# Expert blocks loaded as 128-byte pieces and turned on VectorE, and attention maxima over 2048 values

### What does this kernel compute?

```python
xn = layernorm(x)
scores = einsum('bqhd,bkhd->hbqk', Q, K)
attn = softmax(scores, axis=1)                    # over b, the 32 sequences
heads = einsum('hbqk,bkhd->bqhd', attn, V)
# layer 0: out[t] = relu(xn[t] @ w1[e].T + b1[e]) @ w2[e].T + b2[e],  e = argmax of the gate
# layer 1: the same with silu and no bias, the two best experts, weighted by a softmax of their gates
```

### Which lines change?

In the attention stage the groups hold 16 sequences (a group's maximum goes over 128 x 2048 values), so there are two groups a unit, and pA is one buffer of four PSUM banks. In the expert stages a block comes in as four DMAs, each of 32 columns, that place the four 32 x 32 squares of those columns side by side on 32 partitions (pieces of 128 bytes); two are issued on SyncE's queue, two on ScalarE's, six blocks ahead. The destination column comes in by a fifth DMA into a tile of its own. One VectorE transpose, which turns each 32 x 32 square, writes xT. TensorE's transpose, its PSUM tile and ScalarE's copy are gone.

```diff
--- before.py
+++ after.py
@@ -11,6 +11,7 @@
 AX = mybir.AxisListType
 
 P = 128
+SQ = 32
 B, S, D = 32, 256, 128
 T = B * S
 TT = 512
@@ -36,6 +37,7 @@
 
 
 RND = 8
+AHEAD = 6
 NB0 = -(-(NS + E - 1) // RND) * RND
 NB1 = -(-(TOPK * NS + E - 1) // RND) * RND
 SPARE = max(NB0 - NS, NB1 - TOPK * NS)
@@ -576,7 +578,7 @@
         with ExitStack() as ph:
             qk = sb("qk", [KROWS, 2, 2, T], BF16, ph)
 
-            GM = 2 * BG
+            GM = 4 * BG
             NM = B // GM
             HT = T // 2
             Ex = sb("Ex", [P, 4, P, B], F32, ph)
@@ -600,7 +602,7 @@
 
             xr = sb("xr", [P, 2, SUB, DR], F32, ph)
             idx = sb("idx", [P, 2, SUB], U32, ph)
-            pA = pb("pA", [P, 2, GM, P], ph)
+            pA = pb("pA", [P, GM, P], ph)
             pB = pb("pB", [P, 2, BG, P], ph)
             pO = pb("pO", [P, NBG, P], ph)
 
@@ -706,11 +708,11 @@
             def _(pe):
                 def s1_group(n, s, qh, kc, g):
 
-                    if not isinstance(n, int) or n >= 2:
-                        pe.wait_ge(b_red, n - 1)
+                    if not isinstance(n, int) or n >= 1:
+                        pe.wait_ge(b_red, n)
                     for c in range(GM):
                         tok = (GM * g + c) * P
-                        ins = nc.tensor.matmul(pA[:, g % 2, c, :],
+                        ins = nc.tensor.matmul(pA[:, c, :],
                                                qk[:, s, 1, kc * HT + tok:kc * HT + tok + P],
                                                qk[:, s, 0, qh * HT + tok:qh * HT + tok + P],
                                                start=True, stop=True)
@@ -772,7 +774,8 @@
                                     s1_waits(s1_h, s1_s, s1_j)
                                 s1_group(NM * (u + 2) + g, s1_s, s1_j // 2, s1_j % 2, g)
                         for g in range(0, NBG, 2):
-                            s1(g // 2)
+                            if g % (NBG // NM) == 0:
+                                s1(g // (NBG // NM))
                             if g == 0:
                                 pe.wait_ge(b_m, u + 1)
                             s2_group(NBG * u + g, s, j, g)
@@ -815,7 +818,7 @@
                     dve.wait_ge(b_s1, NM * u + g + 1)
                     if g == 0 and u >= 1:
                         dve.wait_ge(b_nm, u)
-                    dve.tensor_reduce(mg[:, :, g], pA[:, g % 2, :, :].rearrange("p b q -> p q b"),
+                    dve.tensor_reduce(mg[:, :, g], pA[:].rearrange("p b q -> p q b"),
                                       AX.X, ALU.max).then_inc(b_red, 1)
 
                 def unit_max(u, j):
@@ -852,8 +855,6 @@
                             half_sum(v, vj, 0)
                         if more:
                             group_max(u + 2, 1)
-                            group_max(u + 2, 2)
-                            group_max(u + 2, 3)
                             unit_max(u + 2, (j + 2) % 4)
                         if summed:
                             half_sum(v, vj, 1)
@@ -1051,7 +1052,6 @@
 
 
         e_x = [sem(f"e_x{i}") for i in range(RND)]
-        e_xp = sem("e_xp")
         e_xT = sem("e_xT")
         e_u = sem("e_u")
         e_w = sem("e_w")
@@ -1064,12 +1064,12 @@
         def experts(pre, layer, xs, y, eb, bs, nb, k0):
 
             with ExitStack() as ph:
-                xb = sb(pre + "xb", [P, RND, DR], F32, ph)
+                xb = sb(pre + "xb", [P, RND, D], F32, ph)
+                tag = sb(pre + "tag", [P, RND, 1], F32, ph)
                 xT = sb(pre + "xT", [P, 2, P], F32, ph)
                 w1s = sb(pre + "w1s", [P, 4, HID], F32, ph)
                 hT = sb(pre + "hT", [P, 2, HC, P], F32, ph)
                 yb = sb(pre + "yb", [P, RND, D], F32, ph)
-                pX = [pb(f"{pre}pX{i}", [P, P], ph) for i in range(2)]
                 pU = [pb(f"{pre}pU{i}", [P, 2, HID], ph) for i in range(2)]
                 pY = [pb(f"{pre}pY{i}", [P, D], ph) for i in range(2)]
                 w1T_flat = w1T[:].rearrange("p e h -> p (e h)")
@@ -1079,6 +1079,12 @@
                 w2L = w2T[:, layer * E:(layer + 1) * E, :, :]
                 block = ph.enter_context(nc.Block())
 
+                def load_part(eng, q, rows, b):
+
+                    eng.dma_start(xb[b * SQ:(b + 1) * SQ, q, :].rearrange("t (a d) -> t a d", d=SQ),
+                                  rows[:, b * SQ:(b + 1) * SQ].rearrange("(a t) d -> t a d", t=SQ))\
+                       .then_inc(e_x[q], 16)
+
                 loads = [0]
 
                 def experts_of(eng, k):
@@ -1096,7 +1102,10 @@
 
                             sp.wait_ge(e_st[q], 16 // RND * (k0 + k - q))
                             settle(sp, settled)
-                        sp.dma_start(xb[:, q, :], xs[bass.ds(first, P), :]).then_inc(e_x[q], 16)
+                        rows = xs[bass.ds(first, P), :]
+                        for b in range(2):
+                            load_part(sp, q, rows, b)
+                        sp.dma_start(tag[:, q, :], rows[:, D:DR], allow_slow_non_contiguous=True).then_inc(e_x[q], 16)
                         if layer == 0 and q == 0 and not beyond(k, 8, nb):
                             sp.dma_start(w1T_flat[:, bass.ds(k * (HID // RND) + E * HID, HID)],
                                          w1_1[:, bass.ds(k * (HID // RND), HID)]).then_inc(c_w1, 16)
@@ -1110,7 +1119,7 @@
                         pool.wait_ge(e_yb, k0 + k + 1)
                         settle(pool, settled)
                         pool.indirect_dma_start(
-                            out=y, out_offset=bass.IndirectOffsetOnAxis(xb[:, q, D:DR].bitcast(U32), 0),
+                            out=y, out_offset=bass.IndirectOffsetOnAxis(tag[:, q, :].bitcast(U32), 0),
                             in_=yb[:, q, :], in_offset=None).then_inc(e_st[q], 16)
                     rounds(pool, nb, body, RND)
                     for q in range(RND):
@@ -1118,12 +1127,6 @@
 
                 @block.tensor
                 def _(pe):
-                    def transpose_x(k, q):
-                        pe.wait_ge(e_x[q], 16 // RND * (k0 + k - q) + 16)
-                        if started(k, 2):
-                            pe.wait_ge(e_xT, k0 + k - 1)
-                        nc.tensor.transpose(pX[q % 2][:], xb[:, q, 0:D], ident[:]).then_inc(e_xp, 1)
-
                     def up(k, q):
                         pe.wait_ge(e_xT, k0 + k + 1)
                         pe.wait_ge(e_w, k0 + k + 1)
@@ -1151,25 +1154,23 @@
                     def body(k, q):
                         if q == 0:
                             es[:] = experts_of(pe, k)
-                        if not beyond(k, 2, nb):
-                            transpose_x(k + 2, (q + 2) % RND)
                         if not beyond(k, 1, nb):
                             up(k + 1, (q + 1) % RND)
                         down(k, q, es[q])
                     es = [None] * (RND + 3)
                     pe.wait_ge(w_in, 32 * E)
-                    transpose_x(0, 0)
-                    transpose_x(1, 1)
                     up(0, 0)
                     rounds(pe, nb, body, RND)
 
                 @block.scalar
                 def _(act):
-                    def copy_x(k, q):
-                        act.wait_ge(e_xp, k0 + k + 1)
-                        if started(k, 2):
-                            act.wait_ge(e_u, k0 + k - 1)
-                        act.copy(xT[:, q % 2, :], pX[q % 2][:]).then_inc(e_xT, 1)
+                    def load_x(k, q):
+                        first = act.value_load(bs[0:1, bass.ds(k, 1)], min_val=0, max_val=E * REG + (SPARE - 1) * P)
+                        if started(k, RND):
+                            act.wait_ge(e_xT, k0 + k - RND + 1)
+                            settle(act, settled)
+                        for b in range(2, 4):
+                            load_part(act, q, xs[bass.ds(first, P), :], b)
 
                     def leave_up(k, q, e):
 
@@ -1188,18 +1189,24 @@
                     def body(k, q):
                         if layer == 0 and q == 0:
                             es[:] = experts_of(act, k)
-                        if not beyond(k, 2, nb):
-                            copy_x(k + 2, (q + 2) % RND)
+                        if not beyond(k, AHEAD, nb):
+                            load_x(k + AHEAD, (q + AHEAD) % RND)
                         if not beyond(k, 1, nb):
                             leave_up(k + 1, (q + 1) % RND, es[q + 1])
                     es = [None] * (RND + 3) if layer == 1 else experts_of(act, 0)
-                    copy_x(0, 0)
-                    copy_x(1, 1)
+                    for k in range(AHEAD):
+                        load_x(k, k)
                     leave_up(0, 0, es[0])
                     rounds(act, nb, body, RND)
 
                 @block.vector
                 def _(dve):
+                    def turn_x(k, q):
+                        dve.wait_ge(e_x[q], 80 // RND * (k0 + k - q) + 80)
```

(8 more changed lines are left out.)

### What does the profiler show before the change?

The page is one execution under the profiler, slowest core; times in us unless marked ns, Lnnn a source line. Parts: engine busy times, 40 slices in busy tenths (PEclk is TensorE's granted clock), DMA queues, the critical chain, the costliest instruction groups (busy, mean ns, idle before and its releaser), DMA issues. The chain is left out here.

```text
span 1733.1 us, 41972 instructions
## 1 busy us (share of the span) xinstructions
PE 1436.6 (83%) x14758; PEld 1112.8 (64%) x14759; DVE 1243.2 (72%) x2603; ACT 886.2 (51%) x1437; POOL 1031.3 (60%) x746
## 2 busy tenths in 40 slices
PE   7868999999999999994499957889888459999970
PEld 5545666666666666652499946666666349999970
DVE  5569999999999999994466537777777553333328
ACT  7728888888888888883144412222222124444430
POOL 6626888888888888888344404555454444444440
PEclk9959999999999999997699968888888679999995
DMA  6963333333333333211633221111110022222218
GB/s 225 306 174 80 82 82 82 82 80 81 80 81 82 85 87 84 67 26 36 191 99 90 72 77 61 62 61 62 61 62 25 25 60 66 65 67 65 64 53 291
DMA packets 113329, 155.19 MB, mean 90 GB/s; under 512 B 18080, under 2 KB 84896, under 8 KB 108576
## 3 DMA queue, kind: packets, MB, share of 16 engines
q1 hardware_dynamic: 88352, 115.03, 24.0%
q0 software_dynamic: 13600, 28.45, 5.0%
q10 hardware_dynamic: 11232, 9.73, 1.7%
HBM read 95.33 MB, written 57.82 MB: 88 GB/s over the span
## 5 line engine op out<-in xcount | busy, mean ns | idle before, releaser
L920 ACT ACTIVATE Ex<-pB 128x512 f32<-128x512 f32 x512 | 514.7, 1082 | 84.2 <-PE pB L730 79.4
L961 POOL TENSOR_TENSOR V<-Ex,R 128x4096 f32<-128x4096 f32 x64 | 474.1, 7409 | 98.6 <-DVE R L840 98.5
L818 DVE TENSOR_REDUCE mg<-pA 128x128 f32<-128x1024 f32 x256 | 297.5, 1204 | 3.8 <-PE pA L713 3.5
L834 DVE TENSOR_REDUCE Z<-Ex 128x64 f32<-128x2048 f32 x128 | 290.7, 2273 | 4.6 <-ACT Ex L920 4.5
L730 PEld LDWEIGHTS pB<-qk 72*128 72x128 bf16 x2048 | 157.8, 97 | 122.4 <-issue 1.1
L725 PE MATMUL pB<-mh,identb 128*128 128x512 bf16 x512 | 196.7, 384 | 36.2 <-ACT Ex L920 34.9
L1112 POOL DMA_INDIRECT y_d<-x1yb,x1xb x136 | 130.3, 958 | 152.8 <-issue 78.8
L730 PE MATMUL pB<-qk 72*128 72x128 bf16 x2048 | 198.9, 219 | 0.0
L725 PE MATMUL pB<-ml,identb 128*128 128x512 bf16 x512 | 194.0, 379 | 0.0
L740 PE MATMUL pO<-V,Vh 128*8 128x128 f32 x4096 | 161.3, 278 | 12.8 <-POOL V L961 12.7
L713 PE MATMUL pA<-qk 72*128 72x128 bf16 x2048 | 162.6, 224 | 8.6 <-DVE mg L818 4.9
(11 more groups left out here) (232 smaller groups left out, 2469.7 us busy)
## 6 DMA issues: line engine op xcount, KB each, us to landing
qk<-qs_d SPq DMA_DIRECT2D x96, 192.0 KB
qk<-ks_d SPq DMA_DIRECT2D x96, 192.0 KB
x1xb<-xs_d SPq DMA_DIRECT2D x136, 64.5 KB
f_ye<-y_d SPq DMA_DIRECT2D x16, 512.0 KB, 4.1
qs_d<-parts SPq DMA_DIRECT2D x16, 384.0 KB, 3.1
ks_d<-parts SPq DMA_DIRECT2D x16, 384.0 KB, 3.2
x0xb<-xs_d SPq DMA_DIRECT2D x72, 64.5 KB
xn_d<-xn SPq DMA_DIRECT2D x16, 258.0 KB, 3.3
```

The costliest lines, as they stand in the source:

```text
L818: dve.tensor_reduce(mg[:, :, g], pA[:, g % 2, :, :].rearrange("p b q -> p q b"), AX.X, ALU.max).then_inc(b_red, 1)
L834: dve.tensor_reduce(Z[:, q], Ex[:, j, q, :], AX.X, ALU.add).then_inc(b_sum, 1)
L920: act.activation(Ex[:, j, :, BG * g:BG * (g + 1)].rearrange("p q b -> p b q"), pB[:, g % 2, :, :], ACT.Exp).then_inc(b_exp, 1)
L961: pool.tensor_tensor(En[:, j % 2, :, :].rearrange("p b q -> p q b"), Ex[:, j, :, :], R[:, j % 2, :].unsqueeze(2).broadcast_to([P, P, B]), ...
```

### How fast was the old version?

| | |
|---|---|
| time, median of three executions | 1737.26 us (1736.99 to 1737.9) |
| the profiled execution | 1735.1 us |
| its span in the profile | 1733.1 us |
| busy: TensorE matmul, VectorE, GpSimd, ScalarE | 1436.6, 1243.2, 1031.3, 886.2 us |
| attention stage, about | 110 to 790 us of the span |
| experts of layer 0, about | 844 to 996 us |
| experts of layer 1, about | 1405 to 1683 us |

### What was predicted before the run?

The prediction took VectorE to set the pace in the attention stage and TensorE in the expert stages. It summed 1737 - 22 (maxima) - 16 (transposes) = 1699 us, with a range of 1678 to 1742 us.

### Did it help?

The edit cost 5.0% of the run time.

The change made the kernel slower: 1823.07 us (median of 8, 1819.9 to 1825.4) against 1736.76 us before in the same session, a ratio of 1.0498 with a 95% interval of 1.0486 to 1.0509. That is 86.3 us more, where 38 us less was forecast; the range ended at 1742 us. The profiled execution took 1817.2 us, its span 1815.5 us.

A forecast was written before the change was run, and what follows sets the result against it.

The forecast's parts named there:

- The step that failed: Expert stages: TensorE, busy 48.59 of 50 us, sets the pace; without the 0.11 us transpose a block needs 1.79 us, not 1.90.
- The step on the pieces: Expert stages: 768 pieces a block, before 256, at about 27 ns of one of 16 engines need 1.3 us, below TensorE's 1.79.
- The way to a slower end that was named: Expert stages: small pieces and their issues on ScalarE set the block at about 2.2 us, 1777 us in all; slower: chance 0.20.
- The step on VectorE: Expert stages: the turn goes to VectorE, which is busy only 15.91 of 50 us.
- The step on the maxima: Attention stage: larger group maxima and a halved unit maximum save 0.35 us a unit, 22 us over 64 units.
- a sum between two maxima: Attention stage: a sum of about 2.3 us between maxima hides the single buffer's wait, so little of the gain is lost.
- 16 us were forecast: Expert stages: removing TensorE's transpose gives 23 us at most over 208 blocks; 16 us were counted.

### Why was the prediction wrong?

**The main cause.** The change made SyncE's instruction stream the slowest thing in the expert stages. For each block SyncE reads a start row into a register, sets up addresses and issues three transfers (two quarters of the block and the destination column), one after the other, in 2.26 us by the trace; TensorE needs 1.79 us for the block. With one register load for eight blocks on SyncE alone, and nothing else different, the time went from 1.0498 to 1.0093 of the kernel before: 70 us of the 86 us. By the traces of the two kernels layer 1 fell by 55 us and layer 0 by 13 us.

**The step that failed: TensorE sets the pace of the experts, so that a block falls to 1.79 us.** The size was right and the conclusion wrong. With the register loads of eight blocks joined on both queues TensorE did run at 1.79 us a block between the turns of the loop. The forecast left out one resource: the time of the queue that issues the loads. It priced the transfers by their pieces on the DMA engines and named the two issues on ScalarE, and never added up SyncE's stream, though the trace of before held the prices: an issue of 128 pieces takes 0.34 us there, the register load 0.27 us and the steps behind it 0.15 us (medians), for every block.

**The step on the pieces: 768 a block at 27 ns each, 1.3 us.** This was too dear: a 128-byte piece cost 13 ns, and the DMA share was 0.30 in the kernel after. The pieces are cleared: with all of them in place and the register loads joined, the loss shrank from 86 to 11 us. The Trainium skill ("Perfetto Trace Analysis", What "DMA-bound" means) counts the issuing engine's sequencer, solid with DMA slices, among the things that a DMA-bound kernel can be bound on; the trace agrees only in part, as the sequencer did set the pace, but half of the 2.26 us are such slices (0.78 and 0.35 us) and the rest is mainly register work. The Trainium skill ("DMA: Bandwidth & Descriptors", Issuing engines are not separate DMA queues) says that the sequencer time to start a DMA is usually small relative to the DMA; for one transfer of the column that holds here (0.35 us to issue, 2.2 us to landing), but for a block the three issues took SyncE 1.13 us, while all transfers, the scatter among them, kept the 16 DMA engines busy for 0.73 us (0.30 of 2.42 us).

**The way to a slower end that was named.** It was blocks at about 2.2 us by small pieces and issues on ScalarE, 1777 us in all. The size of a block was near (2.26 us, 2.42 with the turns of the loop), the queue was the wrong one, so that the nearness is luck. With ScalarE's register loads joined too the kernel took 1742.99 us, with SyncE's alone 1748.22 us, and the intervals of the two ratios overlap.

**The step on VectorE: it has room for the turn, busy 15.91 of 50 us.** Busy share said nothing of order, and that row is of layer 1. In layer 0 VectorE also does half of the activations, and the turn stood behind them: with the register loads joined a block of layer 0 took 2.21 us, and TensorE's weight loads had a gap of 0.35 us in each block, until the turn was done. Putting the turn ahead of the activations took 1742.99 us to 1724.01 us, 19 us. In the kernel as changed both causes held layer 0. SyncE waited for nothing there, at about 2.6 us a block, and in some rounds blocks went by at the turn's 2.21 us (turns at 906.09, 908.30, 910.51 and 912.72 us). No run puts the turn ahead without joining the loads, so what it is worth alone is not shown.

**The step on the maxima: 22 us less.** This term was mis-sized: the maxima alone gained 9.6 us (ratio 0.9924 to 0.9957). The durations came as forecast, 2.23 to 2.29 us for 2048 values and 0.42 us for the unit maximum. By the traces two things took the rest. First, a unit fell only from 10.56 to 10.31 us, by 0.25 and not by 0.35 us: the scores of a unit's second group are now ready only when the sum before the maximum has ended, so that the maximum starts 0.05 us after the sum, where it started 0.09 us before the sum's end. Second, the forecast counted on a sum between two maxima, to hide the wait for the single buffer; at the start of the stage there is no sum yet. VectorE waited 11.8 us for scores there, before 3.5 us, and the fourth unit maximum came 6.3 us later after the first maximum than before. Over 64 units 0.25 us is 16 us; less 6.3 us it is 9.7 us, which is what arrived.

**What the transposes were worth.** With one register load for eight blocks on both queues and the turn ahead of the activations the kernel took 0.9956 of the time before, and with the maxima alone 0.994: the turn by VectorE in place of the transpose on TensorE gained nothing that these runs can tell, where 16 us were forecast. The steady block did fall from 1.90 to 1.79 us. By the trace layer 1 took 264.0 us in place of 270.5 and layer 0 148.9 in place of 144.9. A round of eight blocks in layer 1 fell by 0.45 us, from 15.99 (1506.58 to 1522.57 us) to 15.54, and not by eight times 0.11: the two steps at the turn of the loop, where the engines read their registers, take 4.83 us in place of 4.62, and the second of them now waits for the turn on VectorE. Why layer 0 lost 4 us is not shown.

### What carries over to other kernels?

When a transfer is split, add up the issuing queue's stream for one step of the loop (register load, address steps, each issue, one after the other) and hold it against the engine that sets the pace; buffers ahead do not help a queue that never gets ahead. A queue that waits for nothing, while its consumer waits for the last thing that it issues, is the sign in the trace. When work moves to an engine with room, look where in that engine's order it lands, in every variant of the loop, not at the busy share.

### What did the runs show of the hardware that was not expected?

- An issue of 128 pieces of 4 bytes (0.35 us) took SyncE as long as one of 128 pieces of 516 bytes before (median 0.338 us) or one of 128 bytes took ScalarE (0.33 us): for the queue that issues it the 0.5 KB of the destination column was as dear as 64.5 KB.
- On the DMA engines 128-byte pieces cost about 13 ns each, so four times as many pieces for the same bytes of a block, and 128 more for its column, raised the share in the experts only from 0.23 to 0.38, at TensorE's pace with the register loads joined.
- Reading one start row into a register cost SyncE 0.27 us for the load and 0.15 us for the register steps behind it (medians), together more than an issue, and joining eight such reads on SyncE was worth 70 us.
